# One layer of attention and a table-coded feed-forward on eight cores: GpSimd negates a head's row maxima ahead of its table leaves, and the output projection's steps are halved

## The chip, the cores and the metric

One Trainium2 chip, eight cores, four to a die. Every core runs the same program on its own half of one of four sequences, and no core talks to another. The metric is the device time of the slowest core in microseconds. The engines are TensorE (PE in the rows; PEld is its weight loading), VectorE (DVE), ScalarE (ACT), GpSimd (POOL) and SyncE (SP), whose queue issues most DMAs.

## The reference, cut to what matters

`x` has shape (4, 512, 1024). Two blocks, each with a layer norm ahead of it and a residual around it:

```python
x = x + attention(layernorm(x))       # 32 heads of 32, causal, Wq Wk Wv Wo with biases
e = norm(layernorm(x)); mask = e > 64
y_l = layernorm(x) @ dequant(qweight, lut4, 4 bits).T
y_h = layernorm(x) @ dequant(qweight, lut8, 8 bits).T
x = x + where(mask, y_h, y_l) + bias
```

`dequant` builds each weight from a code: bit p of the code lies in bit plane p, and the code picks an entry of the row's table (16 entries at 4 bits). The 8-bit path runs only if a norm is above the threshold, which a flag decides at run time.

## The kernel before, in words

A core holds 512 tokens of its sequence for keys and values and 256 of them (two tiles of 128) for queries and output. Matrix products run in pairs of float32r parts: a high part (`w_hi`, rounded by ScalarE) and the rest (`w_lo`, a subtraction by GpSimd or VectorE), three products for one.

The weights come as 32 chunks of 512 KB (`w_chunks`): two for the first group of heads, eight for V, fourteen more for Q and K, and from chunk 24 (`WO_CHUNK`) eight of the output projection Wo. SyncE loads them with `load_w`. Chunks 26 and 27 go to room in `late`, which lies over `xT_lo`, so they wait until the last projection has read it; each later chunk waits until the one before it in the same room has been split. SyncE also issues `stack(g)`, twelve DMAs that move a group's Q and K parts into place, behind a wait for `qk_lo_done` of that group. All these stand in one queue, in the order of the code.

The middle of the kernel is a loop over 37 slots (`SLOTS`), which every engine's program runs through in its own order. Slot s holds for head s: the scores of the next head on TensorE, the transposition of head s's negated maxima (`fill` "max"), the scores turned with the maxima in them (`scores_turned`), ScalarE's exponential, every second slot the product with the values (`attend`) and the transposition of two heads' output (`fill` "heads"), and pieces of the Q and K projections of later groups. VectorE takes the maxima of head s+1 first in slot s (`maximum`), then part of the decoding of the 4-bit weights, then what the other engines need of it.

All transposed things go through one bank, `tr_ps`. A `fill` waits on `tr_free` until the last filling has been read: by ScalarE for maxima and weights, by VectorE (`att`, L979) for "heads".

The decoding works on eight output tiles o of 128 rows, twelve VectorE operations each (`dequantize`): four planes spread into masks, one comparison, and seven selections by `copy_predicated` (L857) among eight leaves. A leaf is `table entry + low bit * difference`; ScalarE (L690) and GpSimd (L556) make them in turn, GpSimd the odd ones: 1 and 3 early, 5 and 7 late. A leaf's order on its engine comes from `leaves_of_slot`: it stands in the slot after the one in which VectorE did the operation that sets the leaf's room free. The ninth operation, the selection by plane 1 between leaves 4 and 5, waits for leaf 5; the tenth for leaf 7. `dq_until` deals the operations out at two a slot, and VectorE does the first of a slot's two right behind `maximum(s + 1)`.

GpSimd in slot s does its leaves of the slot, then `negative(s + 1)`: a multiplication by -1 into the high row (L569) and the rest into the low row (L571), behind a wait for that head's maxima; then a chunk's low part if there is one.

From slot 25 on there are no projections left and TensorE puts steps of the output projection into the slots (`output_step`, matmuls at L1266). A step is one of Wo's eight chunks times one tile of tokens, two halves of 512 columns, three matmuls each.

Of the kernel before, what the change touches and what calls it, by code (L numbers as in the profile page):

```python
# [17 lines left out]
HEADS, HD = 32, 32  # L18
# [4 lines left out]
GROUPS = HEADS // GH  # L23
# [3 lines left out]
HALVES = D // 512  # L27
# [25 lines left out]
WO_CHUNK = QK_CHUNK + 2 * GROUPS  # L53
F_CHUNK = WO_CHUNK + KT
# [70 lines left out]
def leaves_of_slot(s):  # L125

    return [(o, j) for o in range(DQ_FIRST, OTILES) for j in range(LEAVES)
            if (dq_until(s - 2) if s else 0) < o * DQ_OPS + LEAF_AFTER[j] <= dq_until(s - 1)]
# [62 lines left out]
def turned(kind, index):  # L191

    return 1 + next(n for n, use in enumerate(PLAN) if use[1:] == (kind, index))


def build(nc, x, w_chunks, bias_cols, rows, bo, fbias, qweight, lut4, lut8, out):
    with ExitStack() as es:
# [47 lines left out]
        attT_hi = sb("attT_hi", [P, GROUPS, QN], F32R)  # L245
# [84 lines left out]
        qk_lo_done = sem("qk_lo_done")  # L330
# [97 lines left out]
        def _(sp):  # L428
            def load_w(n):
                if raw_uses(n):  # L430

                    wait_low(sp, max(i for i in range(n) if raw_home(i) == raw_home(n)))
                elif n >= WO_CHUNK:

                    sp.wait_ge(w_used, WO_CHUNK)
                sp.dma_start(raw_chunk(n), w_chunks[n]).then_inc(w_loaded[raw_home(n)], 16)
# [58 lines left out]
            for s in range(HEADS):  # L495
                n = SLOT_CHUNK + 2 + s // 2
                if s % 2 == 0 and n < WO_CHUNK + 2:
                    load_w(n)
                if s % 2 == 0 and WO_CHUNK + 3 <= n < F_CHUNK + 1:
                    load_w(n - 1)  # L500
                for o in range(5, OTILES):
                    if dq_until(s - 1) < (o - 2) * DQ_OPS + DQ_SPREAD <= dq_until(s):
                        load_words(o)
                for g, m in qk_parts_of_slot(s):
                    if m == K:
                        stack(g)
                if s in (HEADS - 6, HEADS - 4):
                    load_late((s - HEADS + 6) // 2)
            load_w(F_CHUNK - 1)
            for t in range(OWN):  # L510
                for half in range(HALVES):
                    cols = slice(half * 512, (half + 1) * 512)
# [23 lines left out]
        def _(pool):  # L536
# [22 lines left out]
            def negative(s):  # L559

                par = s % 2
                pool.wait_ge(max_done, s + 1)
                if s == 0:
                    pool.wait_ge(max_cols_set, 2 + 2 * OWN)
                if s >= 2:

                    pool.wait_ge(tr_fill, turned("max", s - 2))
                hi = max_cols[par][:, :, ROW_MAX]
                pool.tensor_scalar(hi, row_max[par][:, :], -1.0, None, ALU.mult).then_inc(neg_max_hi, 1)  # L569
                pool.wait_ge(neg_max_hi, s + 1)  # L570
                pool.tensor_tensor(max_cols[par][:, :, ROW_MAX + 1], row_max[par][:, :], hi.bitcast(F32), ALU.add)\  # L571
                    .then_inc(neg_max_done, 1)
# [41 lines left out]
            for n in range(3, SLOT_CHUNK):  # L614
# [4 lines left out]
                for o, j in leaves_of_chunk(n):  # L619
                    if leaf_engine(o, j) == BY_POOL:  # L620
                        leaf(o, j)
            for s in range(SLOTS):
                for o, j in leaves_of_slot(s):
                    if leaf_engine(o, j) == BY_POOL:
                        leaf(o, j)
                if s + 1 < HEADS:
                    negative(s + 1)
                n = chunk_of_slot(s - 1)
                if n is not None and not by_vector(n):
                    split_lo(pool, n)  # L630
                if s in (HEADS - 2, HEADS):

                    t = (s - HEADS + 2) // 2
                    pool.wait_ge(late_loaded[t], 16)
                    pool.dma_start(x1[t], bo.partition_broadcast(P), accum_op=ALU.add).then_inc(x_bias_done[t], 16)
# [467 lines left out]
        def _(pe):  # L1103
# [64 lines left out]
            def attend(pair):  # L1168


                if pair == 0:
                    pe.wait_ge(values_ones, 1)
                pe.wait_ge(exp_done, 2 * pair + 2)
                if pair:
                    pe.wait_ge(pv_copied, pair)
                for i, (tile, q0, at) in enumerate(PRODUCTS):
                    for place in range(2):
                        rows = slice(place * 2 * HD, place * 2 * HD + HD + 1)
                        mm = pe.matmul(pv_ps[rows, q0:QN], values[:, tile, 2 * pair + place, :],  # L1179
                                       probs[(2 * pair + place) % PROBS][:, at:at + QN - q0],  # L1180
                                       start=(i == 0), stop=(i == 3))
                mm.then_inc(pv_done, 1)
# [74 lines left out]
            project(3 * STEPS, STEPS_FIRST)  # L1257

            pe.wait_ge(v_copied, 2 * TILES)
            def token_layer(first_chunk, kt, t, hi_part, lo_part, done):  # L1260

                hi, lo = chunk(first_chunk + kt)
                tokens = slice(t * P, (t + 1) * P)
                for half in range(HALVES):
                    for part, (a, w) in enumerate(((hi_part, hi), (hi_part, lo), (lo_part, hi))):
                        mm = pe.matmul(banks[OUT_BANKS[2 * t + half]], a[:, kt, tokens],  # L1266
                                       w[:, half * 512:(half + 1) * 512],
                                       start=(kt == 0 and part == 0), stop=(kt == KT - 1 and part == 2))
                    if done is not None and kt == KT - 1:
                        mm.then_inc(done, 1)  # L1270
                return mm

            def output_step(kt, t):
# [14 lines left out]
                elif kt == KT - 1:  # L1288
# [1 line left out]

            early = {HEADS - 7: [(0, 0)], HEADS - 6: [(1, 0)], HEADS - 5: [(2, 0)], HEADS - 3: [(3, 0)],
                     HEADS - 1: [(4, 0)], HEADS: [(0, 1)], HEADS + 1: [(5, 0), (1, 1)],
                     HEADS + 3: [(2, 1), (6, 0)], HEADS + 4: [(3, 1)]}
            steps = STEPS_FIRST
            for s in range(SLOTS):
                until = min(2 * GROUPS * STEPS, STEPS_FIRST + STEPS_SLOT * (s + 1))
                if s + 1 < HEADS:
                    scores(s + 1)  # L1300
                fills = list(fills_of_slot.get(s, []))
                if s < HEADS:
                    fill(*fills.pop(0))
                middle = min(until, steps + STEPS_SLOT // 2)
                project(steps, middle)
                if s % 2 == 0 and 2 <= s <= HEADS:
                    attend((s - 2) // 2)
                for f in fills[:1]:
                    fill(*f)
                if s < HEADS:  # L1310
                    scores_turned(s)
                project(middle, until)
                steps = until
                if s < HEADS + 4:
                    for step in early.get(s, []):
                        output_step(*step)
                for f in fills[1:]:
                    fill(*f)
# [111 lines left out]
```

## Time and profile before

| | |
|---|---|
| median of 3 runs | 306.54 us (305.87 to 318.99) |
| profiled execution, its own time | 307.09 us |
| its span, slowest core (core 7) | 305.2 us |
| spans of the eight cores | 299.9 to 305.2 us |
| PE busy | 260.4 us (85%) |
| DVE busy | 233.4 us (76%) |
| ACT busy | 158.2 us (52%) |
| POOL busy | 145.3 us (48%) |

Times in rows count from the start of the span of core 7. The kernel has three stretches: up to 88 us the layer norm, the V projection and the first Q and K; from 88 to 265 the loop over slots; then the second layer norm and the feed-forward. A row's bracket says how long the engine stood idle before it and who ended that.

### The profile page before, as it was taken

The page shows a single profiled execution, that of the slowest core. Times are in us where ns is not written, and L with a number is a line of the kernel's source. Part 1 is how long each engine was busy: PE and PEld are TensorE (multiplying, and loading weights), DVE is VectorE, ACT ScalarE, POOL GpSimd, SP SyncE. Part 2 cuts the span into 40 slices and gives each one's busy share as a digit, 9 for nine tenths or more (in the row PEclk, how much of TensorE's full clock was granted, in tenths as well). Part 3 has the DMA queues.
Part 4 walks back from the last instruction along what each step waited for, and adds up shares of the span by engine and source line. Part 5 has one row for each costly group of instructions (what it writes and reads, how often), then busy time and mean ns, then how long its engine had stood idle before and what let it go on. Part 6 is the DMA issues. An engine that isn't in the chain of part 4 may idle for free.

```text
span 305.2 us, 4434 instructions; the slowest of 8 cores (299.9 to 305.2 us)
## 1 busy us (share of the span) xinstructions
PE 260.4 (85%) x1593; PEld 207.0 (68%) x1593; DVE 233.4 (76%) x300; ACT 158.2 (52%) x215; POOL 145.3 (48%) x170
## 2 busy tenths in 40 slices
PE   0486999999897899989998999896869878979992
PEld 0376887888786687867776878774646656757781
DVE  1568589989479988798799888969994769577621
ACT  1224643451863468854964787459435573281500
POOL 3656453660555664718185647372945480045100
PEclk9999999999999999999999999999787799999997
DMA  6889477202506427225356251623586034000832
GB/s 144 167 204 347 126 138 172 84 5 78 140 22 158 112 59 156 90 66 131 108 131 163 69 134 34 170 53 93 133 256 228 1 65 72 2 0 0 104 108 73
DMA packets 16826, 33.55 MB, mean 110 GB/s; under 512 B 7808, under 2 KB 7808, under 8 KB 16800
## 3 DMA queue, kind: packets, MB, share of 16 engines
q1 hardware_dynamic: 16064, 31.02, 39.3%
q0 software_dynamic: 736, 2.20, 4.9%
q8 instruction: 15, 0.25, 0.4%
q14 instruction: 11, 0.09, 0.1%
HBM read 22.72 MB, written 1.05 MB: 78 GB/s over the span
## 4 chain that ended last, share of the span: by engine, by line
PE 48%; DVE 15%; issue 9%; ACT 8%; POOL 8%; DMA 5%; SPq 5%; ACTq 0%; DVEq 0%; POOLq 0%
PE k_ps L1130 10%; SPq L452 5%; PE score_ps L1266 5%; PE score_ps L1227 4%; PE st_ps L1227 4%; DVE look L857 3%; PE q_ps L1130 3%; DMA ffn_w<-x 3%; PE q_ps L1266 2%; PE pv_ps L1179 2%; PE k_ps L1266 2%; PE st_ps L1162 2%; PE q_ps L1227 2%; PE pv_ps L1227 2%; PE tr_ps L1227 2%
## 5 line engine op out<-in xcount | busy, mean ns | idle before, releaser
L569 POOL TENSOR_SCALAR max_cols<-row_max 128x2 fp32r<-128x2 f32 x32 | 27.7, 864 | 65.0 <-DVE row_max L843 64.9
L556 POOL TENSOR_SCALAR look<-masks,lut_diff,lut 128x1024 f32<-128x1024 uint16 x23 | 41.7, 1815 | 31.1 <-DVE masks L879 23.8
L857 DVE COPY_PREDICATED ffn_w<-masks,look 128x1024 int32<-128x1024 uint16 x24 | 40.5, 1687 | 0.6
L857 DVE COPY_PREDICATED look<-masks,look 128x1024 int32<-128x1024 uint16 x24 | 33.3, 1386 | 4.6 <-POOL look L556 4.6
L690 ACT ACTIVATE look<-masks,lut,lut_diff 128x1024 f32<-128x1024 uint16 x22 | 27.3, 1239 | 9.2 <-DVE ffn_w L857 9.1
L766 ACT ACTIVATE probs<-st_ps 128x768 f32<-128x768 f32 x32 | 25.9, 811 | 11.0 <-PE st_ps L1165 10.6
L1130 PE MATMUL k_ps<-xT_hi,w_hi 128*128 128x512 f32 (+1 forms) x72 | 28.4, 395 | 1.3 <-POOL w_lo L405 1.3
L1130 PE MATMUL k_ps<-xT_hi,w_lo 128*128 128x512 f32 (+1 forms) x72 | 26.6, 370 | 0.0
L1130 PE MATMUL k_ps<-xT_lo,w_hi 128*128 128x512 f32 (+1 forms) x72 | 26.6, 369 | 0.0
L870 DVE TENSOR_TENSOR masks<-words,places 128x1024 uint16<-128x1024 uint16 x32 | 25.8, 821 | 0.0
L842 DVE TENSOR_REDUCE row_max<-score_ps 128x1 f32<-128x256 f32 x32 | 13.5, 422 | 15.3 <-PE score_ps L1151 15.3
L736 ACT ACTIVATE stack<-tr_ps 4x256 fp32r<-4x256 f32 x32 | 12.1, 377 | 25.3 <-PE tr_ps L1192 25.1
L1179 PE MATMUL pv_ps<-probs,values 128*33 128x256 f32 (+1 forms) x256 | 23.9, 329 | 1.3 <-ACT probs L766 1.3
L1130 PE MATMUL q_ps<-xT_hi,w_hi 128*128 128x256 f32 x64 | 20.8, 325 | 2.2 <-DVE xT_lo L827 1.4
L1192 PE MATMUL tr_ps<-identr,max_cols 128*100 128x128 f32 x64 | 12.4, 276 | 11.7 <-POOL max_cols L571 7.2
L843 DVE TENSOR_REDUCE row_max<-score_ps 128x1 f32<-128x512 f32 x32 | 22.0, 687 | 0.0
L664 ACT ACTIVATE w_hi<-w_raw 128x1024 fp32r<-128x1024 f32 x12 | 12.6, 1054 | 17.4 <-DMA w_raw<-w_chunks 12.8
L1162 PE MATMUL st_ps<-stack 100*128 100x128 f32 (+1 forms) x128 | 21.6, 292 | 0.0
L1179 PEld LDWEIGHTS pv_ps<-probs,values 128*33 128x33 f32 x256 | 13.4, 111 | 11.2 <-issue 2.2
L1130 PE MATMUL q_ps<-xT_lo,w_hi 128*128 128x256 f32 x64 | 18.9, 295 | 0.0
L1130 PE MATMUL q_ps<-xT_hi,w_lo 128*128 128x256 f32 x64 | 18.8, 294 | 0.0
L1192 PEld LDWEIGHTS tr_ps<-identr,max_cols 128*100 128x100 f32 x64 | 8.4, 172 | 15.0 <-issue 6.9
(270 smaller groups left out, 722.6 us busy)
## 6 DMA issues: line engine op xcount, KB each, us to landing
stack<-qk_parts SPq DMA_DIRECT2D x96, 96.0 KB, 2.2
w_raw<-w_chunks SPq DMA_DIRECT2D x14, 512.0 KB, 6.1
early<-w_chunks SPq DMA_DIRECT2D x14, 512.0 KB, 6.6
ffn_w<-x SPq DMA_DIRECT2D x4, 512.0 KB, 5.2
late<-w_chunks SPq DMA_DIRECT2D x4, 512.0 KB, 5.2
late<-x SPq DMA_DIRECT2D x2, 512.0 KB, 9.0
late<-bo POOLq DMA_DIRECT2D x2, 512.0 KB, 5.8
late<-fbias POOLq DMA_DIRECT2D x2, 512.0 KB, 8.4
```

What stands on the lines that cost most here:

```text
L556: pool.tensor_scalar(look_buffer(o, LEAF_TO[j]).bitcast(F32), low_bit[:, :], lut_diff[:, o, j:j + 1], lut[:, o, 2 * j:2 * j + 1], ALU.mult ...
L569: pool.tensor_scalar(hi, row_max[par][:, :], -1.0, None, ALU.mult).then_inc(neg_max_hi, 1)
L690: act.activation(look_buffer(o, LEAF_TO[j]).bitcast(F32), low_bit[:, :], ACT.Identity, bias=lut[:, o, 2 * j:2 * j + 1], scale=lut_diff[:, ...
L766: act.activation(probs[s % PROBS][:, :], st_ps[:, 0:6 * P], ACT.Exp, scale=SCALE)\
L843: dve.tensor_reduce(row_max[par][:, 1:2], score_ps[:, 512:1024], AXIS.X, ALU.max).then_inc(max_done, 1)
L857: dve.copy_predicated(dst, masks[plane][:, :], src).then_inc(dq_done, 1)
L870: dve.tensor_tensor(masks[plane][:, :].rearrange("p (s h) -> p s h", s=SPAN), halves.unsqueeze(1).to_broadcast([P, SPAN, D // SPAN]), plac ...
L1130: return pe.matmul(proj_bank(n % 2)[:, t0:t1], w[:, kt * P:(kt + 1) * P], xt[:, kt, t0:t1], start=start, stop=(i == STEPS - 1 and t1 == (Q ...
L1162: pe.matmul(st_ps[:, at:at + QN - q0], ks[:, tile * P:(tile + 1) * P], qs[:, q0:QN], start=(at % 512 == 0), stop=False)
L1179: mm = pe.matmul(pv_ps[rows, q0:QN], values[:, tile, 2 * pair + place, :], probs[(2 * pair + place) % PROBS][:, at:at + QN - q0], start=(i ...
L1227: mm = pe.matmul(banks[2 * t + half], a[:, kt, tokens], w[:, half * 512:(half + 1) * 512], start=(kt == 0 and part == 0), stop=(kt == KT - ...
L1266: mm = pe.matmul(banks[OUT_BANKS[2 * t + half]], a[:, kt, tokens], w[:, half * 512:(half + 1) * 512], start=(kt == 0 and part == 0), stop= ...
```

## The change

GpSimd's `negative(s + 1)` stands ahead of the leaves of slot s and no longer behind them. SyncE loads chunk 27 right behind chunk 26, ahead of the last `stack`, and each later chunk one turn of two slots earlier. Ten of TensorE's output steps' halves are placed apart: `output_half` puts one half of a step between the filling of the maxima and what follows it in the slot, and one behind `scores_turned`. Nothing is added to or taken from the work; the count of instructions of each engine is the same.

```diff
@@ SyncE, loop over s @@
-                if s % 2 == 0 and WO_CHUNK + 3 <= n < F_CHUNK + 1:
-                    load_w(n - 1)
+                if s % 2 == 0 and WO_CHUNK + 3 <= n:
+                    if n == WO_CHUNK + 3:
+
+                        load_w(n - 1)
+                    load_w(n)
...
-            load_w(F_CHUNK - 1)
@@ GpSimd @@
             for s in range(SLOTS):
+                if s + 1 < HEADS:
+                    negative(s + 1)
                 for o, j in leaves_of_slot(s):
                     if leaf_engine(o, j) == BY_POOL:
                         leaf(o, j)
-                if s + 1 < HEADS:
-                    negative(s + 1)
                 n = chunk_of_slot(s - 1)
@@ TensorE @@
+            middle_half = {HEADS - 7: (0, 0), HEADS - 5: (1, 1), HEADS - 3: (3, 0), HEADS - 1: (4, 0)}
+            last_half = {HEADS - 7: (0, 1), HEADS - 6: (1, 0), HEADS - 5: (2, 0), HEADS - 4: (2, 1),
+                         HEADS - 3: (3, 1), HEADS - 1: (4, 1)}
+            early = {HEADS: [(0, 1)], HEADS + 1: [(5, 0), (1, 1)],
                      HEADS + 3: [(2, 1), (6, 0)], HEADS + 4: [(3, 1)]}
...
+                if s in middle_half:
+                    output_half(*middle_half[s])
                 for f in fills[:1]:
                     fill(*f)
                 if s < HEADS:
                     scores_turned(s)
                 project(middle, until)
                 steps = until
+                if s in last_half:
+                    output_half(*last_half[s])
```

In `early` the first tile's steps of slots 25 to 31 stood before: (0, 0), (1, 0), (2, 0), (3, 0) and (4, 0) in slots 25, 26, 27, 29 and 31. In `middle_half` and `last_half` a pair is the chunk of Wo and the half.

The first place is GpSimd in slots 6 and 7, the maxima of heads 7 and 8 and the two late leaves of output tile 3 (`look2` and `spare` are the leaves' rooms). Before:

```order
L569 TENSOR_SCALAR max_cols1<-row_max1 128x2
L571 TENSOR_TENSOR max_cols1<-row_max1,max_cols1 128x2
L556 TENSOR_SCALAR look2<-masks0,lut_diff,lut 128x1024
L556 TENSOR_SCALAR spare<-masks0,lut_diff,lut 128x1024
L569 TENSOR_SCALAR max_cols0<-row_max0 128x2
L571 TENSOR_TENSOR max_cols0<-row_max0,max_cols0 128x2
```

and now:

```order
L571 TENSOR_SCALAR max_cols1<-row_max1 128x2
L573 TENSOR_TENSOR max_cols1<-row_max1,max_cols1 128x2
L571 TENSOR_SCALAR max_cols0<-row_max0 128x2
L573 TENSOR_TENSOR max_cols0<-row_max0,max_cols0 128x2
L558 TENSOR_SCALAR look2<-masks0,lut_diff,lut 128x1024
L558 TENSOR_SCALAR spare<-masks0,lut_diff,lut 128x1024
```

The two leaves now stand behind the negation of head 8, and so behind its wait for head 8's maxima. The same happens at nine heads: 5, 11, 17, 23 and 29 with leaves 1 and 3, and 8, 14, 20 and 26 with leaves 5 and 7.

The second place is TensorE in slot 27, from the maxima's filling on. Before:

```order
L1192 MATMUL tr_ps<-identr,max_cols1 100x128 x2
L1197 MATMUL tr_ps<-ident,pair_out0 128x128 x2
L1162 MATMUL st_ps<-stack0 128x256 x2
L1162 MATMUL st_ps<-stack0 128x128 x2
L1164 MATMUL st_ps<-mask_kq,identb 128x128
L1165 MATMUL st_ps<-mask_kq,identb 128x128
L1266 MATMUL q_ps<-w_hi2,attT_hi 128x512
L1266 MATMUL q_ps<-w_lo2,attT_hi 128x512
L1266 MATMUL q_ps<-w_hi2,attT_lo 128x512
L1266 MATMUL k_ps<-w_hi2,attT_hi 128x512
L1266 MATMUL k_ps<-w_lo2,attT_hi 128x512
L1266 MATMUL k_ps<-w_hi2,attT_lo 128x512
```

and now:

```order
L1194 MATMUL tr_ps<-identr,max_cols1 100x128 x2
L1268 MATMUL k_ps<-w_hi1,attT_hi 128x512
L1268 MATMUL k_ps<-w_lo1,attT_hi 128x512
L1268 MATMUL k_ps<-w_hi1,attT_lo 128x512
L1199 MATMUL tr_ps<-ident,pair_out0 128x128 x2
L1164 MATMUL st_ps<-stack0 128x256 x2
L1164 MATMUL st_ps<-stack0 128x128 x2
L1166 MATMUL st_ps<-mask_kq,identb 128x128
L1167 MATMUL st_ps<-mask_kq,identb 128x128
L1268 MATMUL q_ps<-w_hi2,attT_hi 128x512
L1268 MATMUL q_ps<-w_lo2,attT_hi 128x512
L1268 MATMUL q_ps<-w_hi2,attT_lo 128x512
```

The second half of chunk 25's step has come from slot 26 into the place between two fillings of `tr_ps`, and the second half of chunk 26's step has gone on to slot 28.

The third place is SyncE's queue around the last `stack`. Before:

```order
L436 DMA late_49<-w_chunks 128x1024
L452 DMA stack1<-qk_parts 32x768 x12
L436 DMA late_49<-w_chunks 128x1024
L436 DMA w_raw0<-w_chunks 128x1024
L459 DMA late_49<-x 128x1024
```

and now:

```order
L436 DMA late_49<-w_chunks 128x1024 x2
L452 DMA stack1<-qk_parts 32x768 x12
L436 DMA w_raw0<-w_chunks 128x1024
L436 DMA w_raw1<-w_chunks 128x1024
L459 DMA late_49<-x 128x1024
```

Chunk 27 has gone ahead of the twelve DMAs of the last group, and chunk 29 ahead of the residual's first tile.

## Rows read from the trace of the kernel before

**Rows 1.** Stretches: us, busy time (count) by engine, granted clock, DMA share, GB/s.
```profile
126.45:165.70 39.25, 37.35 (x277) 29.29 (x276) 35.37 (x47) 25.55 (x37) 20.71 (x23) 1.00 0.46 110
...
226.61:233.44 6.83, 6.16 (x24) 5.10 (x24) 2.78 (x7) 2.00 (x4) 4.06 (x4) 0.50 0.98 326
240.26:243.67 3.41, 3.41 (x13) 2.55 (x11) 2.93 (x2) 1.18 (x2) 1.77 (x1) 0.50 0.01 2
```
**Rows 2.** Waits, added up: who waited for whom, total us, times, longest.
```profile
PE tr_ps L1192 <- POOL max_cols L571: 7.2, 6, 1.9
```
**Rows 3.** Timeline, 124 to 130 us: start, length, instruction, [idle before <- who ended it].
```profile
124.32 1.19 POOL L556 TENSOR_SCALAR look<-masks,lut_diff,lut 128x1024 f32<-128x1024 uint16 x1
...
125.50 1.20 POOL L556 TENSOR_SCALAR spare<-masks,lut_diff,lut 128x1024 f32<-128x1024 uint16 x1
...
126.88 0.68 DVE L843 TENSOR_REDUCE row_max<-score_ps 128x1 f32<-128x512 f32 x1
...
127.48 1.36 DVE L857 COPY_PREDICATED look<-masks,look 128x1024 int32<-128x1024 uint16 x1
...
127.65 1.22 POOL L569 TENSOR_SCALAR max_cols<-row_max 128x2 fp32r<-128x2 f32 x1 [0.95 <-DVE row_max L843]
...
128.93 0.29 DVE L979 TENSOR_TENSOR att<-tr_ps,inv_sum 128x128 f32<-128x128 f32 x1
...
129.30 0.37 PE L1192 MATMUL tr_ps<-identr,max_cols 128*100 128x128 f32 x2
...
129.40 1.35 DVE L857 COPY_PREDICATED look<-masks,spare 128x1024 int32<-128x1024 uint16 x1 [0.18 <-ACT look L690]
```
**Rows 4.** The chain that ended last, in order of time, 127.5 to 133.2 us: start, length, what.
```profile
131.85 0.67 DVE qk_parts L832
...
132.54 0.52 SPq L452
```
**Rows 5.** Timeline of GpSimd, 143 to 146 us.
```profile
144.17 0.21 POOL L569 TENSOR_SCALAR max_cols<-row_max 128x2 fp32r<-128x2 f32 x1
144.46 0.20 POOL L571 TENSOR_TENSOR max_cols<-row_max,max_cols 128x2 fp32r<-128x2 f32 x1
```
**Rows 6.** Timeline, 247 to 252.5 us: the last two leaves and their first reader.
```profile
249.44 1.49 POOL L556 TENSOR_SCALAR spare<-masks,lut_diff,lut 128x1024 f32<-128x1024 uint16 x1
...
249.86 2.26 DVE L857 COPY_PREDICATED look<-masks,look 128x1024 int32<-128x1024 uint16 x1 [2.32 <-POOL look L556]
```
**Rows 7.** Timeline, 154 to 160.5 us: the late leaves of the next tile, head 14.
```profile
154.89 2.15 DVE L857 COPY_PREDICATED ffn_w<-masks,look 128x1024 int32<-128x1024 uint16 x1
...
157.85 1.46 DVE L857 COPY_PREDICATED look<-masks,look 128x1024 int32<-128x1024 uint16 x1
...
159.57 2.38 POOL L405 TENSOR_TENSOR w_lo<-early,w_hi 128x1024 fp32r<-128x1024 f32 x1
...
159.60 3.55 DVE L857 COPY_PREDICATED look<-masks,spare 128x1024 int32<-128x1024 uint16 x1
```
**Rows 8.** Timeline, 217 to 231 us: heads 26 and 27, chunk 27, an output step.
```profile
218.92 3.53 DVE L857 COPY_PREDICATED look<-masks,spare 128x1024 int32<-128x1024 uint16 x1
...
224.65 1.06 ACT L664 ACTIVATE w_parts<-late 128x1024 fp32r<-128x1024 f32 x1 [4.46 <-DMA late<-w_chunks]
...
226.07 0.36 PE L1192 MATMUL tr_ps<-identr,max_cols 128*100 128x128 f32 x2 [1.86 <-POOL max_cols L571]
...
226.85 0.38 ACT L736 ACTIVATE stack<-tr_ps 4x256 fp32r<-4x256 f32 x1
...
227.28 0.69 PE L1197 MATMUL tr_ps<-ident,pair_out 128*128 128x128 f32 x2 [0.85 <-ACT stack L736]
...
230.14 0.63 PE L1266 MATMUL k_ps<-w_hi,attT_hi 128*128 128x512 f32 x1
...
230.56 0.63 PE L1266 MATMUL k_ps<-w_lo,attT_hi 128*128 128x512 f32 x1
```
**Rows 9.** Timeline of TensorE, 238 to 246 us: the filling behind the maxima, slot 29.
```profile
239.41 0.44 PE L1197 MATMUL tr_ps<-ident,pair_out 128*128 128x128 f32 x2 [1.14 <-ACT stack L736]
```

More of the change, by code:

```diff
@@ L1259, in _, with token_layer @@
             pe.wait_ge(v_copied, 2 * TILES)
-            def token_layer(first_chunk, kt, t, hi_part, lo_part, done):
+            def token_layer(first_chunk, kt, t, hi_part, lo_part, done, halves=range(HALVES)):
                 hi, lo = chunk(first_chunk + kt)
                 tokens = slice(t * P, (t + 1) * P)
-                for half in range(HALVES):
+                for half in halves:
                     for part, (a, w) in enumerate(((hi_part, hi), (hi_part, lo), (lo_part, hi))):
@@ L1289, in output_step, with output_half @@
                     mm.then_inc(out_done, 1)
-            early = {HEADS - 7: [(0, 0)], HEADS - 6: [(1, 0)], HEADS - 5: [(2, 0)], HEADS - 3: [(3, 0)],
-                     HEADS - 1: [(4, 0)], HEADS: [(0, 1)], HEADS + 1: [(5, 0), (1, 1)],
+            def output_half(kt, half):
+                pe.wait_ge(tr_free, turned("group", kt))
+                if kt == 0:
+                    pe.wait_ge(qk_lo_done, 2 * GROUPS)
+                token_layer(WO_CHUNK, kt, 0, attT_hi, attT_lo, None, (half,))
+            middle_half = {HEADS - 7: (0, 0), HEADS - 5: (1, 1), HEADS - 3: (3, 0), HEADS - 1: (4, 0)}
+            last_half = {HEADS - 7: (0, 1), HEADS - 6: (1, 0), HEADS - 5: (2, 0), HEADS - 4: (2, 1),
+                         HEADS - 3: (3, 1), HEADS - 1: (4, 1)}
+            early = {HEADS: [(0, 1)], HEADS + 1: [(5, 0), (1, 1)],
                      HEADS + 3: [(2, 1), (6, 0)], HEADS + 4: [(3, 1)]}
```

## The prediction, made before the changed kernel ran

> **What bounds the kernel now.** I read the stretches first, then the waits, the chain that ended last, and the timelines of the places that the change touches. From head 8 to head 15 TensorE is busy 37.35 of 39.25 us, at the full granted clock (2.4 GHz), and VectorE 35.37 [rows 1]. So whatever stops it there is paid. What stops it is seldom GpSimd: of 32 heads' fillings six waited for the negated maxima, 7.2 us in all [rows 2], and none of the six belongs to a head whose negation the change moves ahead of leaves (the one such wait shown, 1.86 us, is head 27's [rows 8]). The chain of waits goes through VectorE behind head 8: the split of K's parts at 131.85, and from there to SyncE's queue at 132.54 [rows 4]. VectorE has next to no slack there: between head 8's maxima and that split it stood idle 0.18 us, before the tenth operation of the decoding [rows 3].
>
> The reader is to see in rows 3 who comes when. GpSimd makes leaves 5 and 7 from 124.32 to 126.70, while VectorE and TensorE do other work. Head 8's maxima end at 127.56 (126.88 + 0.68). VectorE's ninth operation starts at 127.48, right behind them, and finds leaf 5 ready. Its `att` at 128.93 frees `tr_ps`, and TensorE fills it again at 129.30 with no idle time.
>
> **GpSimd, the late leaves (heads 8, 14, 20, 26).** Now leaf 5 waits for the negation of head 8, and this for head 8's maxima, which VectorE makes just ahead of the operation that reads leaf 5. What was a parallel branch becomes a row of dependent steps: the negation starts 0.09 us behind the maxima [rows 3]; undisturbed it takes 0.49 us from its start to the end of its second part [rows 5]; leaf 5 takes 1.19 us and leaf 7 another 1.20 [rows 3]. Whether VectorE's selection runs beside leaf 7 or behind it is the open point. The row nearest to it is the last pair of leaves, where the same operation already came right behind leaf 5: it started at 249.86 and took 2.26 us, to 252.12, which is 1.19 us after leaf 7's end at 250.93 (249.44 + 1.49) [rows 6]. So it stood still until leaf 7 was done. The Trainium skill (SBUF — State Buffer, "Who interferes with whom") has the rule: a VectorE instruction with two SBUF inputs and a GpSimd instruction that reads SBUF exclude each other, and whichever starts first holds the port for its whole length. By that rule the sum would be the one with the wait; without the rule and that row it would be 1.2 us less a pair.
>
> I take the wait. The ninth operation then ends 0.09 + 0.49 + 1.19 + 1.20 + 1.19 = 4.16 us behind the maxima, at 131.72, where it ended at 128.84 (127.48 + 1.36): 2.88 us late. TensorE's filling, held by `att`, is late by as much, and the tenth operation by 2.88 - 0.18 = 2.70. Everything behind them on both engines moves along; I see no slack to take it up. Head 20 repeats the pattern (the same 0.18 us), so 2 x 2.70 = 5.4 us. The other end, with no wait for leaf 7: 4.16 - 1.19 - 1.20 + 1.36 = 3.13, at 130.69, or 1.85 - 0.18 = 1.67 a head.
>
> At head 14 the leaves disturbed VectorE before: a copy that takes 1.36 us elsewhere [rows 3] took 2.15 at 154.89 [rows 7]. The ninth operation's start marks the maxima's end within 0.08 us (head 8), so they ended at 157.93; with the leaves gone from there they come 0.79 earlier, at 157.14. The ninth operation ends at 157.14 + 4.16 = 161.30 instead of 159.31 (157.85 + 1.46), 2.0 us late. Then GpSimd's split, 2.38 us at 159.57 before, goes next and holds the tenth operation as it did before (3.55 us instead of 1.35 [rows 7]): it ends at 161.30 + 2.38 + 1.19 = 164.87 instead of 163.15 (159.60 + 3.55), 1.7 us late. Bounds here: 1.0 without the wait for leaf 7, and 2.5 if the maxima don't come earlier. Head 26 has the same shape (3.53 us at 218.92 [rows 8]), 1.7 us.
>
> **GpSimd, the early leaves (heads 5, 11, 17, 23, 29).** They come up to 4 us later, but their reader is an operation of the next slot, and VectorE waits for scores or for ScalarE in between. The negation comes earlier by up to 2.4 us (the leaf that runs into 144.17 at head 11 [rows 5]), but the fillings of these heads stand behind TensorE's own work: none is among the six that waited [rows 2]. Nothing either way.
>
> **SyncE.** Chunk 27 was issued behind the last `stack`, and ScalarE stood 4.46 us for it [rows 8]. That goes. What is late next is head 27's filling, at 226.07, which waited 1.86 us for GpSimd; it ends at 226.43, and with a free ScalarE the copy behind it starts at about 226.47, not 226.85: 0.38 us earlier [rows 8]. So of 4.46 us 0.4 are worth something; the rest was beside another wait. Of head 26's 1.7 us 1.3 remain. SyncE's queue holds nothing else that is waited for: the last `stack` goes half a microsecond later at most, beside a chunk in flight; the later chunks and the residual have slots to spare.
>
> **TensorE's halves.** In slot 27 the half step now stands in the 0.85 us that TensorE waited for ScalarE [rows 8], in slot 29 in 1.14 us [rows 9]; the step behind it shrinks from six matmuls to three. At half the clock (1.2 GHz), as granted in 226.61 to 233.44 and 240.26 to 243.67 [rows 1], a matmul takes 0.42 us from start to start [rows 8], so 3 x 0.42 = 1.27 us are saved twice, 2.5 us. Slot 28 has a half more, which lies in a wait for VectorE; slots 25 and 31 I cost at nothing, since VectorE and ScalarE's exponential set the pace there. I take -2.4; at full clock it would be half of that, -1.2.
>
> **The clock.** TensorE now stands about 2.9 us at heads 8 and 20, about 2 at 14 and 26. In the full stretch there was no such stop and the granted clock stayed 1.00 [rows 1]; behind the two waits before 227.28 (1.86 and 0.85 us, together 2.7 [rows 8]) it was 0.50 for 6.83 us. Bounds: nothing, or a stretch of 3.41 us at 0.50 behind each of four stops, 1.7 us of work lost each, 6.8. I take one such loss, 1.7.
>
> **Sum.** 5.4 + 1.7 + 1.3 - 2.4 + 1.7 = +7.7 us. The profiled execution took 307.09 us and its span 305.2, so 1.9 lie around it and stay; 307.09 + 7.7 = 314.8. The median of the runs shown, 306.54, is 0.55 lower: **314.2 us**, 2.5% slower.
>
> **Rivals.**
> 1. The select doesn't wait for leaf 7, or much of the lateness is taken up. For it: two records of rows 6 overlap, so GpSimd's times are rough. Against: its 2.26 us. Two times 1.67, 1.0 at head 14, 0.6 at head 26, -2.4 and no loss of clock make +2.5, **309.1**. Chance 0.15.
> 2. Not slower: the tail's clock holds. With the halves in the gaps of slots 25 to 31, TensorE might stay at 2.4 GHz where it ran at 1.2. It was busy 6.16 and 3.41 us in those two stretches, 9.57 [rows 1]; without the 2.5 that I have counted above 7.1 remain, and at twice the clock half of that, 3.5 us, comes back. 7.7 - 1.7 - 3.5 = +2.5, **309.0**, no slower than a measurement can tell. It decides this if both stretches come out at 1.00. Against it: the stop at head 26 stands just ahead. The Trainium skill (TensorE: Matmul & The Clock Gate, "What's actually happening") says that the throttled state is the default and activity lifts it, which is for this rival in the tail and for rival 4 in the slots. Chance 0.08.
> 3. The change does not do at heads 8 and 20 what I say, since the ninth operation was to wait for something else anyway. Against: 127.48 follows the maxima at once. Then only SyncE's 0.4 and the halves' 2.4 remain, **303.7**; with rival 2's clock 300.2, and a little less would be faster. Chance 0.05.
> 4. The clock falls behind every stop: 7.7 + 3 x 1.7 = +12.8, **319.3**. Chance 0.10.
>
> My forecast keeps 0.62; its own range is 311 to 318. The range for 8 in 10, **308 to 319**, takes in rivals 1 and 2 and leaves out rival 3, half of rival 4 and what lies off the bounds of rivals 1 and 2. This kernel's measurement tells about 2% from no change, 300.4 to 312.7 us. Above it lie most of my forecast (0.52 of 0.62) and rival 4: slower 0.62. Within: rivals 1, 2, most of 3, and the rest of the forecast: 0.35. Faster, from rival 3's end: 0.03.
>
> **What would show it.** At heads 8 and 20 VectorE idle some 1.8 us ahead of the ninth operation (L859 now), released by GpSimd's leaf, then a selection of about 2.4 us; head 8's filling on TensorE waiting some 2.9 us for `att`; the same waits, smaller, at 14 and 26. ScalarE's wait for chunk 27 gone, and the half steps inside the gaps behind the fillings. I am wrong if those selections start within half a microsecond of the maxima, if TensorE's stops at heads 8 and 20 are under 1.5 us, or if stops of that size are there and the slots behind them catch up.

## The result and the profile after

The changed kernel took **313.98 us** in the median of four runs (313.33 to 315.57). Two of the four runs of the kernel before that stand beside it were in a slow state (318.99 and 319.06 us); against the other two (305.87 and 306.54) it is 1.026 times the time, with a 95% interval from 1.019 to 1.033: it is slower, and whether by more than 2% is not settled. In three later sessions the kernel before took 308.26, 308.07 and 308.38 us in the median of 13, 13 and 11 runs; beside those the changed kernel, which was not run again, would be some 5.8 us slower, not 7.5. The profiled execution took 314.19 us, its span is 312.4 (core 6), where it was 305.2 (core 7).

The first lines of the page, busy time of each engine and the granted clock in 40 slices:

```profile
PE 259.3 (83%) x1593; PEld 205.6 (66%) x1593; DVE 230.3 (74%) x300; ACT 159.0 (51%) x215; POOL 141.3 (45%) x170
...
PEclk9998999999999999979999999999996999999999
```

Every engine but ScalarE is busy for less time than before, and the span is 7 us longer: the time went into waits, none into work. The waits added up, of the changed kernel (who waited, for whom, total us, times, longest):

```profile
PE tr_ps L1194 <- POOL max_cols L573: 8.8, 6, 3.0
PE tr_ps L1194 <- DVE att L981: 7.1, 4, 2.5
...
DVE look L859 <- ACT look L692: 3.7, 2, 1.9
DVE look L859 <- issue: 3.7, 2, 1.9
DVE look L859 <- POOL spare L558: 3.3, 5, 1.0
```

The second of them is the lateness that was forecast: four fillings wait for `att`. The third and fourth are VectorE's idle time ahead of the ninth operation at heads 8, 14, 20 and 26, 1.85 us each; whom it waited for there is told below. The first answers to [rows 2]: still six waits for the negated maxima, 7.2 us before and 8.8 now, and the longest has grown from 1.9 to 3.0. The last is a wait that the prediction's sum has not got: VectorE waits for leaf 7 (`spare`).

Where in the program the time is, a table shows that cuts the loop over slots at the fillings of the maxima. Each number is the time from the first matmul of one head's filling to that of a later head's, read from TensorE's timeline of every core, median of the eight cores. The stretches left out came out alike in all kernels (heads 9 to 13: 19.34 us; 16 to 19: 15.43; 28 to 29: 4.62), but for 21 to 25, of which more below.

| kernel | 7–9 | 13–16 | 19–21 | 25–27 | 27–28 | 29–30 | 30–31 |
|---|---|---|---|---|---|---|---|
| before | 8.83 | 15.43 | 8.81 | 11.70 | 6.55 | 5.78 | 4.02 |
| changed | 11.10 | 17.27 | 11.09 | 13.23 | 5.52 | 3.57 | 5.55 |
| GpSimd's order alone | 11.11 | 17.46 | 11.10 | 13.28 | 5.95 | 6.16 | 4.06 |
| loads and halves alone | 8.82 | 15.46 | 8.81 | 11.55 | 5.32 | 3.55 | 5.40 |

The loss lies at the four heads with the late leaves (8, 14, 20, 26), 7.9 us by the table, and a smaller one of 1.5 us from head 30 to 31; the gain lies between heads 27 and 30. Added up the table gives 6.2 us. The stretch 27 to 28 is the least certain: in the kernel before it went from 5.47 to 7.09 us from core to core, with the arrival of chunk 27.

**Head 8** in the changed kernel, timeline of GpSimd, VectorE and TensorE (start, length, instruction, idle time before it):

```profile
129.65 0.68 DVE L845 TENSOR_REDUCE row_max<-score_ps 128x1 f32<-128x512 f32 x1
...
130.42 0.21 POOL L571 TENSOR_SCALAR max_cols<-row_max 128x2 fp32r<-128x2 f32 x1 [3.29 <-DVE row_max L845]
130.72 0.20 POOL L573 TENSOR_TENSOR max_cols<-row_max,max_cols 128x2 fp32r<-128x2 f32 x1
130.90 1.20 POOL L558 TENSOR_SCALAR look<-masks,lut_diff,lut 128x1024 f32<-128x1024 uint16 x1
132.09 2.27 POOL L558 TENSOR_SCALAR spare<-masks,lut_diff,lut 128x1024 f32<-128x1024 uint16 x1
...
132.19 1.30 DVE L859 COPY_PREDICATED look<-masks,look 128x1024 int32<-128x1024 uint16 x1 [1.85 <-ACT look L692]
...
133.93 0.39 PE L1194 MATMUL tr_ps<-identr,max_cols 128*100 128x128 f32 x2 [1.71 <-DVE att L981]
...
134.45 1.32 DVE L859 COPY_PREDICATED look<-masks,spare 128x1024 int32<-128x1024 uint16 x1 [0.57 <-POOL spare L558]
```

These answer to [rows 3]. The maxima end at 130.33, the negation follows after 0.09 us and leaf 5 ends at 132.10. VectorE stands for 1.85 us. The row names a leaf of ScalarE as the releaser, but that one is leaf 6, which the ninth operation does not read; it waits for leaves 4 and 5, ScalarE had made leaf 4 by 125.99, and the selection starts 0.09 us behind GpSimd's leaf 5. Up to here it is as forecast. Then the ninth operation does not wait for leaf 7. It takes 1.30 us, and it is leaf 7 that gets longer, 2.27 us instead of the 1.20 of [rows 3]. The tenth operation, which reads leaf 7, then waits 0.57 us for it. It ends 5.44 us behind the maxima (134.45 + 1.32 - 130.33), where it ended 3.19 us behind them before: 2.25 us late, and the stretches 7 to 9 and 19 to 21 are longer by 2.27 and 2.28.

**Heads 14 and 26** have, as before, GpSimd's low part of a chunk behind the leaves. Head 14 in the changed kernel, same columns:

```profile
160.93 0.69 DVE L845 TENSOR_REDUCE row_max<-score_ps 128x1 f32<-128x512 f32 x1
...
163.37 2.28 POOL L558 TENSOR_SCALAR spare<-masks,lut_diff,lut 128x1024 f32<-128x1024 uint16 x1
...
163.47 1.30 DVE L859 COPY_PREDICATED look<-masks,look 128x1024 int32<-128x1024 uint16 x1 [1.85 <-issue]
...
165.62 2.37 POOL L405 TENSOR_TENSOR w_lo<-early,w_hi 128x1024 fp32r<-128x1024 f32 x1
...
165.74 3.46 DVE L859 COPY_PREDICATED look<-masks,spare 128x1024 int32<-128x1024 uint16 x1 [0.57 <-POOL spare L558]
```

The last two rows answer to the last two of [rows 7]: the tenth operation waits for leaf 7 and then for the low part. The stretch 13 to 16 is 1.84 us longer than before, and 25 to 27, with head 26, 1.53.

**Head 31**, in slots 29 and 30, is where a part of the halves' gain was lost again. Changed kernel, same columns:

```profile
248.12 2.39 POOL L405 TENSOR_TENSOR xT_hi<-w_raw,xT_hi 128x1024 fp32r<-128x1024 f32 x1
...
248.62 3.08 DVE L859 COPY_PREDICATED ffn_w<-masks,look 128x1024 int32<-128x1024 uint16 x1
...
249.73 0.22 PE L1153 MATMUL score_ps<-mask_qk,identb 128*128 128x128 bf16 x1
...
251.59 0.41 DVE L844 TENSOR_REDUCE row_max<-score_ps 128x1 f32<-128x256 f32 x1
251.91 0.68 DVE L845 TENSOR_REDUCE row_max<-score_ps 128x1 f32<-128x512 f32 x1
...
255.31 0.36 PE L1194 MATMUL tr_ps<-identr,max_cols 128*100 128x128 f32 x2 [3.02 <-POOL max_cols L573]
```

Head 31's scores are complete at 249.95, but VectorE takes its maxima only at 251.59. It is held in a selection that takes 3.08 us instead of 1.3: this one stands until GpSimd's low part of chunk 28 is done (250.51), and its remaining 1.19 us follow. TensorE then waits 3.02 us for the negated maxima. From head 29 to 30 the changed kernel is 2.21 us faster, from 30 to 31 it is 1.53 slower.

### The profile page after: what moved, and what is told of

Read it like the earlier page. It is cut to its first block and busy times, and to the rows that moved or that the text cites. A ratio compares the mean times of both kernels' runs of the same rounds, so it can differ in the third digit from the quotient of the medians.

```text
span 312.4 us, 4439 instructions; the slowest of 8 cores (307.8 to 312.4 us)
## 1 busy us (share of the span) xinstructions
PE 259.3 (83%) x1593; PEld 205.6 (66%) x1593; DVE 230.3 (74%) x300; ACT 159.0 (51%) x215; POOL 141.3 (45%) x170
## 5 line engine op out<-in xcount | busy, mean ns | idle before, releaser
L571 POOL TENSOR_SCALAR max_cols<-row_max 128x2 fp32r<-128x2 f32 x32 | 24.2, 756 | 78.0 <-DVE row_max L845 78.0
L558 POOL TENSOR_SCALAR look<-masks,lut_diff,lut 128x1024 f32<-128x1024 uint16 x23 | 37.1, 1615 | 28.7 <-DVE masks L881 21.4
L859 DVE COPY_PREDICATED ffn_w<-masks,look 128x1024 int32<-128x1024 uint16 x24 | 38.9, 1619 | 0.6
L1132 PE MATMUL k_ps<-xT_hi,w_hi 128*128 128x512 f32 (+1 forms) x72 | 29.2, 405 | 1.3 <-POOL w_lo L405 1.3
L1132 PE MATMUL k_ps<-xT_lo,w_hi 128*128 128x512 f32 (+1 forms) x72 | 27.3, 379 | 0.0
L1132 PE MATMUL k_ps<-xT_hi,w_lo 128*128 128x512 f32 (+1 forms) x72 | 27.3, 379 | 0.0
L1181 PE MATMUL pv_ps<-probs,values 128*33 128x256 f32 (+1 forms) x256 | 25.0, 339 | 1.6 <-ACT probs L768 1.6
L859 DVE COPY_PREDICATED look<-masks,spare 128x1024 int32<-128x1024 uint16 x8 | 17.0, 2128 | 3.4 <-POOL spare L558 3.3
```

The source lines that it names most:

```text
L558: pool.tensor_scalar(look_buffer(o, LEAF_TO[j]).bitcast(F32), low_bit[:, :], lut_diff[:, o, j:j + 1], lut[:, o, 2 * j:2 * j + 1], ALU.mult ...
L859: dve.copy_predicated(dst, masks[plane][:, :], src).then_inc(dq_done, 1)
L1132: return pe.matmul(proj_bank(n % 2)[:, t0:t1], w[:, kt * P:(kt + 1) * P], xt[:, kt, t0:t1], start=start, stop=(i == STEPS - 1 and t1 == (Q ...
```

## The experiments

**1. Which part of the change costs, and which gains.** GpSimd's order alone, on the kernel before:

```diff
 for s in range(SLOTS):
+    if s + 1 < HEADS:
+        negative(s + 1)
     for o, j in leaves_of_slot(s):
         ...
-    if s + 1 < HEADS:
-        negative(s + 1)
```

> GpSimd's new order alone, on the kernel before. Theory (the late leaves behind the negation cost the time): the stretches between two heads' fillings of the maxima, median of eight cores, come out as in the changed kernel, heads 7 to 9 about 11.1 us (before 8.8), 13 to 16 about 17.3 (15.4), 19 to 21 about 11.1 (8.8), 25 to 27 about 13.2 (11.7); the tail from head 27 on as before. Total about 8 us above the kernel before. Rival (the moved loads and half steps disturb the slots): no change against the kernel before, all these stretches within 0.2 us of it.

Measured: 316.46 us against 308.26, ratio 1.024 (1.016 to 1.032), with all four stretches of late leaves as long as in the changed kernel within 0.2 us (table). The other two parts together, with GpSimd's old order (the diff of SyncE and TensorE as it stands above, without that of GpSimd):

> The loads and the half steps without GpSimd's new order. Theory: heads 7 to 27 as in the kernel before, heads 27 to 28 and 29 to 30 shorter by 1 and 2 us, heads 30 to 31 longer by 1.5 us, because GpSimd's split of chunk 28 holds VectorE there whatever TensorE does; total 1 to 2.5 us below the kernel before. Rival 1 (the loads and half steps carry the loss): 5 us or more above it. Rival 2 (GpSimd's new order makes heads 30 to 31 long): heads 30 to 31 about 4.0 us as before, total 3.5 us below.

Measured: 306.68 us, ratio 0.9955 (0.993 to 0.998). So the reordering of GpSimd makes the whole loss, and the rest is a small gain. Head 31 loses 1.38 us here too (4.02 to 5.40), without GpSimd's new order.

**2. Late and early leaves apart.** The changed kernel with the negation first only where leaves 5 and 7 stand (heads 8, 14, 20, 26):

```diff
+leaves = [(o, j) for o, j in leaves_of_slot(s) if leaf_engine(o, j) == BY_POOL]
+behind = [(o, j) for o, j in leaves if j >= 4]
+for o, j in leaves:
+    if (o, j) not in behind:
+        leaf(o, j)
 if s + 1 < HEADS:
     negative(s + 1)
-for o, j in leaves_of_slot(s):
-    if leaf_engine(o, j) == BY_POOL:
-        leaf(o, j)
+for o, j in behind:
+    leaf(o, j)
```

> The changed kernel with the negation ahead of the leaves only at heads 8, 14, 20 and 26 (leaves 5 and 7); at heads 5, 11, 17, 23 and 29 (leaves 1 and 3) the leaves go first as in the kernel before. Theory: as the changed kernel within 0.5 us, 7 to 8 us above the kernel before. Rival (the early leaves carry part of the loss): 2 us or more below the changed kernel.

Measured: 316.61 us, ratio 1.025 (1.016 to 1.034). That is 2.6 us above the changed kernel's 313.98 and so outside the 0.5 us expected, but from another session; by the ratios (1.025 and 1.026) the two are alike. The stretches 7 to 9, 19 to 21 and 25 to 27 are those of the changed kernel (11.10, 11.10, 13.23). And the kernel before with the negation first only at the early leaves (the same edit with `j < 4`):

> The kernel before with the negation ahead of the leaves only at heads 5, 11, 17, 23 and 29 (leaves 1 and 3). Theory: no change, every stretch between heads' fillings within 0.2 us of the kernel before, total within 1 us; the negation of heads 11 and 23 about 2 us earlier without any gain. Rival: heads 10 to 12 or 22 to 24 move by 0.5 us or more, either way.

Measured: 308.42 us in a single run against a median of 308.26, with 8.81, 15.43 and 8.81 us in the first three columns. Three stretches moved by more than the 0.2 us expected: 21 to 25 is 0.32 longer and 25 to 27 0.33 shorter, and 27 to 28 is 0.40 longer, within its scatter. So no cost of the early leaves is to be seen, and the late ones carry the loss.

**3. Is it the row of dependent steps, or the order as such?** The changed kernel with leaf 5 ahead of the negation and only leaf 7 behind it (the edit under 2 with `j == 7`):

> The changed kernel, but at heads 8, 14, 20 and 26 leaf 5 goes ahead of the negation and only leaf 7 behind it. Theory (the ninth operation's wait for leaf 5 is what holds both engines; leaf 7 costs the smaller part): the ninth operation starts right behind the maxima again, TensorE's filling of these heads waits no longer for VectorE, and the tenth waits for leaf 7 by about 1 us; heads 7 to 9 and 19 to 21 about 9.8 us (changed kernel 11.1, before 8.8), heads 13 to 16 below 16.5 (17.3 and 15.4); total 3 to 5 us below the changed kernel. Rival (leaf 7 is what costs, the ninth operation's lateness being hidden): these stretches stay at 11 us or more.

Measured: 314.24 us, ratio 1.018 (1.012 to 1.023). Head 8, same columns as above:

```profile
130.50 1.34 DVE L863 COPY_PREDICATED look<-masks,look 128x1024 int32<-128x1024 uint16 x1
...
130.67 1.21 POOL L571 TENSOR_SCALAR max_cols<-row_max 128x2 fp32r<-128x2 f32 x1 [2.11 <-DVE row_max L849]
...
132.14 1.20 POOL L558 TENSOR_SCALAR spare<-masks,lut_diff,lut 128x1024 f32<-128x1024 uint16 x1
...
133.43 1.35 DVE L863 COPY_PREDICATED look<-masks,spare 128x1024 int32<-128x1024 uint16 x1 [1.20 <-POOL spare L558]
```

The ninth operation now follows the maxima at once, TensorE's filling with it, and only the tenth operation still waits, 1.20 us, for leaf 7. The stretches 7 to 9 and 19 to 21 come out at 9.83 and 9.84, 1.0 longer than before instead of 2.3. So the wait for leaf 5 and the wait for leaf 7 are two terms, of about 1.3 and 1.0 us. The stretch from 13 to 16 did not follow (17.41): there the low part holds the tenth operation in either case (3.47 us at 164.38). From 21 to 25 four cores lost clock in this run (20.9 us), two in the changed kernel (below). The 3 to 5 us expected in the total did not come: by the ratios (1.018 and 1.026) this run gives back about 2.6 us, and the intervals of the two overlap.

**4. The loads, the halves.** The loads alone, on the kernel before:

> The moved loads alone on the kernel before. Theory: ScalarE's wait of 4.5 us for chunk 27 is gone, heads 27 to 28 shorter by 0.4 us, nothing else; total within 1 us of the kernel before. Rival 1 (that wait bounded the end, since the chain of waits runs through it): 3 to 4 us faster between heads 25 and 29. Rival 2 (chunk 27 ahead of the last stack delays that stack): heads 25 to 29 longer.

Measured: 306.83 us, a single run, against 308.07. ScalarE's wait of 4.46 us in [rows 8] is gone (0.88 us at the same place, for another DMA), and from 27 to 28 the time is 5.94 instead of 6.55. That much, 0.6 us, GpSimd's order alone gives there too (5.95), and so do the halves alone (5.86, below), neither of which moves a load; why is not shown. The halves alone:

> The half steps alone on the kernel before. Theory: heads 29 to 30 shorter by 2.2 us (5.8 to 3.6), heads 27 to 28 by up to 0.8, heads 30 to 31 longer by 1.4 us (4.0 to 5.4), so at most 1.5 us faster in all. Rival (the give-back at head 31 comes with the loads, chunk 28 arriving one turn earlier): heads 30 to 31 about 4.0.

Measured: 306.90 us, ratio 0.995 (0.992 to 0.999); 5.86, 3.55 and 5.40 us in the last three columns. Slots 29 and 30, same columns:

```profile
240.74 2.39 POOL L405 TENSOR_TENSOR xT_hi<-w_raw,xT_hi 128x1024 fp32r<-128x1024 f32 x1
...
241.41 2.89 DVE L857 COPY_PREDICATED ffn_w<-masks,look 128x1024 int32<-128x1024 uint16 x1
...
247.93 0.36 PE L1192 MATMUL tr_ps<-identr,max_cols 128*100 128x128 f32 x2 [2.87 <-POOL max_cols L571]
```

The same place in the kernel before, VectorE:

```profile
240.32 2.88 DVE L857 COPY_PREDICATED ffn_w<-masks,look 128x1024 int32<-128x1024 uint16 x1
243.92 0.42 DVE L842 TENSOR_REDUCE row_max<-score_ps 128x1 f32<-128x256 f32 x1 [0.72 <-PE score_ps L1151]
```

The selection that stands behind the low part is as long there (2.88 us and 2.89), but head 31's scores come late enough that VectorE still waits 0.72 us for them afterwards. With the half step away they are early, and the selection is the next bound.

**5. Move that low part.** The changed kernel with chunk 28's low part one place earlier, ahead of the negation of head 30:

```diff
+if s == HEADS - 3:
+    split_lo(pool, WO_CHUNK + 4)
 if s + 1 < HEADS:
     negative(s + 1)
 ...
 n = chunk_of_slot(s - 1)
-if n is not None and not by_vector(n):
+if n is not None and not by_vector(n) and n != WO_CHUNK + 4:
     split_lo(pool, n)
```

> The changed kernel with GpSimd's split of chunk 28 in slot 29 ahead of the negation of head 30, no longer behind it. Theory (that split holds VectorE's selection, 3.1 us instead of 1.4, and so head 31's maxima): the selection takes 1.3 to 1.5 us, heads 30 to 31 about 4.0 us instead of 5.5, heads 29 to 30 unchanged at 3.6; total 1 to 1.5 us below the changed kernel. Rival (head 31's maxima are late for another reason, the scores): heads 30 to 31 stay at 5.4 or more, or the time moves into heads 29 to 30, since head 30's negation then waits for the split.

Measured: 315.02 us, ratio 1.022 (1.017 to 1.027); 4.62 us from 30 to 31 instead of 5.55. Same columns:

```profile
245.75 2.81 POOL L405 TENSOR_TENSOR xT_hi<-w_raw,xT_hi 128x1024 fp32r<-128x1024 f32 x1
...
247.18 1.93 DVE L874 TENSOR_TENSOR masks<-words,places 128x1024 uint16<-128x1024 uint16 x1
...
249.44 1.33 DVE L861 COPY_PREDICATED ffn_w<-masks,look 128x1024 int32<-128x1024 uint16 x1
```

The selection is short again. So the low part was what held it; but 1.25 us of the wait now stand at a spreading of planes earlier in the slot (1.93 instead of 0.68), because in this kernel GpSimd comes to the low part late, behind two leaves that now stand behind the negation of head 29. So 0.6 of the 1.5 us expected did not come back, and the total does not show the rest: its ratio, 1.022, and the changed kernel's 1.026 have intervals that overlap. The same move with GpSimd's old order, on the loads and halves:

> The kernel before with the half steps and the moved loads, GpSimd in its old order, and GpSimd's low part of chunk 28 moved from behind the negation of head 30 to ahead of it (slot 29). Theory (the gain of slot 29's half comes back in slot 30 because VectorE's selection of slot 29 waits for that low part): from 29 to 31 as in the changed kernel with the same move, 3.55 + 4.62 us instead of 3.55 + 5.40; 306.7 less 0.8 gives about 305.9 us, ratio about 0.992. Rival (VectorE pays for the low part wherever it stands): no different from the loads and halves alone, 306.7 us, 0.9955.

Measured: **304.56 us** against 308.38, ratio 0.989 (0.987 to 0.992); from 30 to 31 4.00 us, all of it back. GpSimd begins the low part at 234.81, well ahead, and the selection of that slot takes 1.34 us.

**6. The same cure at heads 14 and 26.** On that kernel, the low parts that hold the tenth operation there go behind the next head's negation:

```diff
+if s in (14, 26):
+    split_lo(pool, chunk_of_slot(s - 2))
 n = chunk_of_slot(s - 1)
-if n is not None and not by_vector(n) and n != WO_CHUNK + 4:
+if n is not None and not by_vector(n) and n != WO_CHUNK + 4 and s not in (13, 25):
     split_lo(pool, n)
```

> The kernel before it in this call, and the two low parts that GpSimd makes behind the negations of heads 14 and 26 moved behind the negations of heads 15 and 27. Theory (at heads 14 and 26 VectorE's tenth operation stands 2.2 us for that low part, 3.55 and 3.53 us instead of 1.35, and VectorE sets the pace there, so this was paid in the kernel before too): the stretches from head 13 to 16 and from 25 to 27 get shorter by 1.0 to 2.2 us each, about 303 us, ratio about 0.983. Rival (the low part takes the same time from VectorE behind head 15's and 27's maxima, and the negations of heads 16 and 28 come late): both stretches within 0.4 us of what they were, about 305.9 us, ratio 0.992.

Measured: **300.99 us** against 308.38, ratio 0.976 (0.973 to 0.980), faster than both kernels. TensorE behind head 15, then VectorE and GpSimd at heads 26 and 27, same columns:

```profile
168.07 0.38 PE L1136 MATMUL q_ps<-xT_hi,w_hi 128*128 128x256 f32 x1 [1.04 <-POOL w_lo L405]
...
219.85 1.30 DVE L863 COPY_PREDICATED look<-masks,spare 128x1024 int32<-128x1024 uint16 x1
...
224.61 2.38 POOL L405 TENSOR_TENSOR w_lo<-late,w_hi 128x1024 fp32r<-128x1024 f32 x1
```

The tenth operation of head 26 takes 1.30 us instead of the 3.53 of [rows 8]; from 25 to 27 the time falls to 9.52 (11.30 in the kernel beside it), from 27 to 28 to 4.55 (5.34). Together that is 2.6 us, more than the 2.2 that the operation gave back, and the total is below the 303 us expected. Behind head 26 every core of the kernel beside it stood at half the clock (1.2 GHz) for 3.41 or 6.83 us; here only cores 0 and 2 did, for 3.41 us. How much of the gain is the clock's no run tells apart. At head 14 the operation is as short (1.34 us), but the stretch from 13 to 16 stays at 15.44: TensorE, which is nearly full there, now waits 1.04 us for the low part itself. By these stretches one of the two moves paid and the other did not; neither was run alone.

## Why the prediction was right or wrong

**Where the loss is: right.** It was put at heads 8, 14, 20 and 26, with nothing at the early leaves; the late ones alone gave 1.025, the early ones alone no change, and nothing behind the four places caught up (19.34 and 15.43 us in the stretches between).

**Who waits at heads 8 and 20: this step failed.** The prediction took it that the ninth operation stands until leaf 7 is done, from [rows 6], and had it end 4.16 us behind the maxima. It ended 3.16 us behind them (132.19 + 1.30 - 130.33), which is its lower end of 3.13. That end, 1.67 us a head and the basis of rival 1, failed too, since it let the tenth operation start at once: with leaf 7 stretched to 2.27 us this one had to wait for it. The term was 2.70 us a head and measured 2.28; TensorE's wait there was 1.71 us, not 2.9; at heads 14 and 26, forecast at about 2, it was 1.16 and 2.54. [rows 6] was the wrong row to go by: there the selection came 0.42 us after leaf 7's recorded start, here 0.10 us. It was the only pair of this kind that the prediction read. The same operation stands behind the same leaves earlier in the trace of the kernel before, at 45.92 us (and again at 66.39), also right behind leaf 5:

```profile
45.82 2.35 POOL L556 TENSOR_SCALAR spare<-masks,lut_diff,lut 128x1024 f32<-128x1024 uint16 x1
45.92 1.38 DVE L857 COPY_PREDICATED look<-masks,look 128x1024 int32<-128x1024 uint16 x1 [1.12 <-POOL look L556]
```

There it did not wait for leaf 7, and leaf 7 was stretched, as it then was at heads 8 and 20. Another row of this kind stood beside the first of [rows 7]. GpSimd's timeline of the kernel before, around the copy that took 2.15 us at 154.89:

```profile
154.65 1.20 POOL L556 TENSOR_SCALAR look<-masks,lut_diff,lut 128x1024 f32<-128x1024 uint16 x1
155.84 2.24 POOL L556 TENSOR_SCALAR spare<-masks,lut_diff,lut 128x1024 f32<-128x1024 uint16 x1
```

The copy stood until the first leaf's end, went ahead of the second, and that one was stretched. The prediction used this copy for its 0.79 us and did not read the leaf beside it.

Of the Trainium skill's rule (SBUF — State Buffer, "Who interferes with whom") the traces agree that the two exclude each other for a whole instruction: every stretched length in the lines shown is, within some 0.3 us, one's own plus what was left of the other's. Who came first could not be read from the recorded starts alone: GpSimd's leaf at 132.09 was recorded 0.10 us ahead of VectorE's selection, and VectorE went first; GpSimd's low part at 165.62 was 0.12 us ahead, and GpSimd went first.

**Heads 14 and 26: right in size, by luck in part.** 1.7 us each, measured 1.84 and 1.53. The low part does hold the tenth operation as [rows 7] showed. But the step that failed at heads 8 and 20 is in this sum too. At head 14 the ninth operation ended 3.15 us behind the maxima (163.47 + 1.30 - 161.62), not 4.16; the low part still began 4.00 us behind them, because leaf 7, stretched to 2.28 us, ended only then. One error made up for the other. All four heads together were 8.8 us and measured 7.9.

**The loads: a small gain, not told apart.** 0.4 was forecast; 0.6 was measured from 27 to 28 in a single execution, and the two other parts of the change each gave as much there. What is shown is that a wait of 4.46 us was worth no more than about half a microsecond, as [rows 8] said.

**The halves: the step "saved twice" failed.** -2.4 was forecast. Alone they gave 0.992 to 0.999 of 308.07 us, 0.4 to 2.5 us, about 1.5 in the middle. Of the two savings of 1.27 us the one in slot 29 came out at 2.21 us, why so much more is not shown, and the one in slot 27 at no more than 0.7 (6.55 to 5.86); 1.53 were lost again at head 31. The prediction did not ask what is late next once head 31's scores are early; the selection behind the low part was there to be seen in the kernel before.

**The clock: a loss of the size forecast, on other cores.** From 88 to 208 us the kernel before stood at the full clock on every core. In the changed kernel every core has one or two stretches of 3.41 us at half the clock (1.2 GHz) there, each behind one of the stops. Two of them, on cores 0 and 6 (stretch, its length, busy us of PE, PEld, DVE, ACT, POOL, granted clock):

```profile
172.78:176.19 3.41, 3.41 (x19) 3.10 (x18) 2.60 (x6) 1.55 (x3) 0.36 (x2) 0.50 0.00 0
...
134.33:137.74 3.41, 3.41 (x20) 2.18 (x21) 3.29 (x4) 1.43 (x2) 0.03 (x1) 0.50 0.00 0
```

On cores 0, 1 and 4 such a stretch fell behind head 15, and the time from 13 to 16 was 18.52 to 18.80 us there and 17.19 to 17.28 on the others: 1.3 to 1.5 lost. On cores 2 and 4 one fell at 201 us, with 20.89 us from 21 to 25 instead of 19.33. On core 6, the slowest, the only one lay behind head 8, where VectorE sets the pace (busy 3.29 of 3.41 us), and cost next to nothing: 7 to 9 took 11.12 us there, and 11.08 to 11.09 on the three cores without such a stretch. So the term of 1.7 us was not in the span that the sum was made for. Its premise was read too strongly as well: the stretch at half the clock began at 226.61 [rows 1], inside the second of the two waits that the prediction set ahead of it (226.43 to 227.28).

**Why the number came out near all the same.** From core 7 before to core 6 after the span grew by 7.2 us; 7.7 were forecast. The four heads gave 7.6 of it, heads 27 to 31 took away 2.2, the other stretches of the loop and the tail 0.9, and 2.7 came from the time up to the first filling, 89.33 us on the one core and 92.05 on the other. That time went from 86.7 to 92.5 us from core to core in kernels that are alike up to there, so it is chance, and nothing in the sum stood for it. By the terms of the sum, on this pair of cores, the heads were forecast too high by 1.2, the clock by 1.7, and the gain of loads and halves (2.8 us) by 0.6: that is 5.4 us measured of 7.7 forecast, and the chance of the slowest core's start made up for most of the rest. The nearness of 314.2 to 313.98 is luck: the experiments confirm the place of the loss, and not the terms.

**The rivals.** The condition of rival 1 held at all four heads and its time did not. Rival 2 fell: the tail's clock is still 0.50 in places (233.32 to 240.15 us on core 6). Rival 3 fell with the first experiment. Rival 4 fell: no core lost time behind more than two of the stops.

## What to carry to other kernels

An operation that waits for a neighbour's small result must not be put ahead of work that the neighbour itself needs next: what ran beside the other engine becomes a row of dependent steps, and all of it is paid where that engine has no slack. Before counting a shortened step as gain, look at which instruction of the next engine comes next and how long it takes there; here a low part of 2.4 us on GpSimd held a 1.3 us selection on VectorE, and moving two such parts away from the selections, each to a place where TensorE was not yet waiting for it, took the kernel with the loads and halves from 0.9955 to 0.976 of the time before, together with what the clock gave. When two engines exclude each other, read both rows of a pair, and every pair of that operation in the trace, with how far the second one arrives behind the first; where they disagree, as here at 0.10 and 0.42 us, either order needs its price.

## What the runs showed of the hardware

- VectorE's selection, recorded 0.10 us behind the start of GpSimd's leaf 7, went ahead of it, and the leaf took 2.27 us instead of 1.20. So it was in 70 of the 71 such pairs in the profiles of the kernel before and the changed one, on all cores; once, on core 0 at head 26 (226.13 us), the leaf went first and the selection took 2.23 us. With the selection some 0.4 us behind the leaf's recorded start, as in [rows 6], the leaf went first in all 16.
- A short recorded lead does not decide it in general: GpSimd's low part, recorded 0.12 us ahead of the tenth operation, went first (165.62 and 165.74), and the selection took 3.46 us.
- GpSimd's multiplication of two columns, 0.21 us by itself, took 1.21 us behind a selection of 1.34 us that had started 0.17 us before it (130.50 and 130.67 in the third experiment).
- A stretch of 3.41 us at half the clock cost 1.3 to 1.6 us behind head 15 and at 201 us, and next to nothing behind head 8, where VectorE was busy 3.29 of the 3.41 us.
